# Attention layer and deformable layer on eight cores: the 1x1 projections in f32 instead of three f16 products, and two DMA groups issued at other places

### What is the reference?

```python
# x: (4, 256, 64, 64) f32; _bn is a scale and a shift per channel
# layer 0: area attention (8 heads of 32, 4 areas of 1024 pixels)
qkv = _bn(_conv(_gn(x), qkv_w), ...)            # 1x1: 256 -> 768 channels
q, k, v = ...                                   # by area and head
attn = softmax(einsum('bhdn,bhdm->bhnm', q, k) * 32 ** -0.5)
out = einsum('bhdm,bhnm->bhdn', v, attn)
pe = _bn(_conv(v_img, pe_w, pad=3, groups=256), ...)   # 7x7, per channel
x = x + _bn(_conv(out + pe, proj_w), ...)       # 1x1
# layer 1: deformable 3x3 convolution
h = _gn(x)
om = _conv2d(h, w_off, b_off)                   # 18 offsets and 9 masks per pixel
# each of the 9 taps samples h bilinearly at its own offset position
x = x + einsum('bcthw,oct->bohw', sampled * mask, w_dcn) + b_dcn
```

### What does the change do?

- Queries, keys and V: the f16 parts of weights and input are gone; weights and normalised input stay f32, and each product is one f32 matmul where there were three f16 ones. V's shift is one f32 product, too. The casts and subtractions that made the parts (on ScalarE, VectorE and GpSimd) are gone, and area 0 is normalised by ScalarE and VectorE, one half of the channels each.
- The zeros around the gather table are stored by 8 DMAs at the start of the attention block, from a zeroed buffer of that block, instead of in layer 1's first stage. The first copy into that buffer waits for them.
- The deformable weights are loaded ahead of the pixels' stores instead of behind them.

```diff
-            PRODUCTS = ((0, 0), (1, 0), (0, 1))
...
-                            elif j == 0:
-                                pe.wait_ge(s_xlo[0], KC)
-                        if m == 0 and n == 2:
-                            pe.wait_ge(s_xlo[0], KC * CH)
+                        if m == 0:
+                            pe.wait_ge(s_xna, c + 1)
+                            pe.wait_ge(s_xnv, c + 1)
...
                         for k in range(KC):
-                            for x, (wpart, part) in enumerate(PRODUCTS):
-                                mm = pe.matmul(qk_bank(m, n)[:, :],
-                                               wqk[:, wpart, k, (2 * g + t) * P:(2 * g + t + 1) * P],
-                                               src[:, part, k, c * 512:(c + 1) * 512],
-                                               start=k == 0 and x == 0, stop=k == KC - 1 and x == len(PRODUCTS) - 1)
+                            mm = pe.matmul(qk_bank(m, n)[:, :], wqk[:, k, (2 * g + t) * P:(2 * g + t + 1) * P],
+                                           src[:, k, c * 512:(c + 1) * 512], start=k == 0, stop=k == KC - 1)
...
                         for k in range(KC):
-                            for x, (wpart, part) in enumerate(PRODUCTS):
-                                mm = pe.matmul(dst[:, v * C:(v + 1) * C], xpart[a][:, part, k, at:at + P],
-                                               wvs[:, wpart, k, :], start=k == 0 and x == 0, stop=False)
-                        mm = pe.matmul(dst[:, v * C:(v + 1) * C], ones16[:, :], vsh[:, :], start=False, stop=True)
+                            pe.matmul(dst[:, v * C:(v + 1) * C], xnorm[a][:, k, at:at + P], wvs[:, k, :],
+                                      start=k == 0, stop=False)
+                        mm = pe.matmul(dst[:, v * C:(v + 1) * C], ones_v, vsh, start=False, stop=True)
...
# ScalarE, start of the attention block
                     for c in range(CH):
-                        sl = slice(c * 512, (c + 1) * 512)
-                        for k in range(KC):
-                            act.activation(xpart[0][:, 0, k, sl], xs[:, 0, k, sl], ACT.Identity,
-                                           bias=gn[:, 0, 2 * k + 1:2 * k + 2], scale=gn[:, 0, 2 * k:2 * k + 1]
-                                           ).then_inc(s_xhi0, 1)
+                        act.activation(xnorm[0][:, 0, c * 512:(c + 1) * 512], xs[:, 0, 0, c * 512:(c + 1) * 512],
+                                       ACT.Identity, bias=gn[:, 0, 1:2], scale=gn[:, 0, 0:1]).then_inc(s_xna, 1)
...
# VectorE, start of the attention block
                     for c in range(CH):
-                        sl = slice(c * 512, (c + 1) * 512)
-                        for k in range(KC):
-                            dve.tensor_scalar(normed[k][:, sl], xs[:, 0, k, sl], gn[:, 0, 2 * k:2 * k + 1],
-                                              gn[:, 0, 2 * k + 1:2 * k + 2], ALU.mult, ALU.add).then_inc(s_xs[0], 1)
-                        for k in range(KC):
-                            dve.wait_ge(s_xs[0], c * KC + k + 1)
-                            dve.wait_ge(s_xhi0, c * KC + k + 1)
-                            dve.tensor_tensor(xpart[0][:, 1, k, sl], normed[k][:, sl], xpart[0][:, 0, k, sl],
-                                              ALU.subtract).then_inc(s_xlo[0], 1)
+                        dve.tensor_scalar(xnorm[0][:, 1, c * 512:(c + 1) * 512], xs[:, 0, 1, c * 512:(c + 1) * 512],
+                                          gn[:, 0, 2:3], gn[:, 0, 3:4], ALU.mult, ALU.add).then_inc(s_xnv, 1)
...
# SyncE, start of the attention block
+                    put(0, 0, 1, GW, REC)
+                    put((GH - 1) * GW, 0, 1, GW, REC)
+                    put(GW + 2, 0, 1, W, C)
+                    put((GH - 2) * GW + 2, C, 1, W, C)
+                    for x in (0, 1, GW - 2, GW - 1):
+                        put(GW + x, 0, GW, GH - 2, REC)
...
# SyncE, layer 1's first stage
-                    sp.wait_ge(s_z0, 1)
-                    put(0, 0, 1, GW, REC)
...
+                    sp.dma_start(wds[:, :, :, :], wd).then_inc(s_wd, 16)
+                    sp.dma_start(bds[:, :], bd).then_inc(s_wd, 16)
                     for a in range(AREA):
                         sp.wait_ge(s_px, (a + 1) * HT)
...
                                 sp.dma_start(dst, pix[W * r:W * r + W, a, :, :]).then_inc(s_tab, 16)
-                    sp.dma_start(wds[:, :, :, :], wd).then_inc(s_wd, 16)
-                    sp.dma_start(bds[:, :], bd).then_inc(s_wd, 16)
                     sp.wait_ge(s_tab, 16 * 4 * AREA)
-                    sp.wait_ge(s_zd, 16 * 8)
```

More of the change, by code:

```diff
@@ L28 @@
 WS = 16.0
-LOW = 32
 PAIRS = H // 2
@@ L103, in build @@
         qk_d = nc.dram_tensor("queries_keys", (HG, 2, P, 2, AN), F16).ap()
-        xn_d = nc.dram_tensor("x_parts_later", (2, P, 2, KC, AN), F16).ap()
+        xn_d = nc.dram_tensor("x_parts_later", (2, P, KC, AN), F32).ap()
         pe_d = nc.dram_tensor("conv_of_values", (C, H * W), F32).ap()
@@ L157, in build, with norm_view @@
             "p (a k n) -> p a k n", a=AREA, k=KC)
-        wqk = sb(layer0, "wqk_parts", [P, 2, KC, 4 * P], F16)
-        wvs = sb(layer0, "wv_parts", [P, 2, KC, C], F16)
-        xhl = sb(layer0, "x_parts", [P, 2, KC, AN], F16)
+        wqk = sb(layer0, "wqk", [P, KC, 4 * P])
+        wvs = sb(layer0, "wvs", [P, KC, C])
+        xwork = sb(layer0, "x_work", [P, KC, AN])
         free = pr[:, :, :, :].rearrange("p r h n -> p (r h n)")
-        def parts_view(start):
-            return free[:, start:start + KC * AN].bitcast(F16).rearrange("p (t k n) -> p t k n", t=2, k=KC)
-        xpart = [parts_view(AREA * KC * AN), xhl, None, parts_view(0)]
+        def norm_view(start):
+            return free[:, start:start + KC * AN].rearrange("p (k n) -> p k n", k=KC)
+        xnorm = [norm_view(AREA * KC * AN), xwork, None, norm_view(0)]
         wpj = sb(layer0, "wpj", [P, KC, KC, P])
-        vsh = sb(layer0, "v_shift_parts", [P, C], F16)
+        yo = sb(layer0, "yo", [P, CH, 512])
+        dnm = sb(layer0, "dnm", [P, CH, 512])
+        vsh, ones_v = dnm[:, 0, 0:C], dnm[:, 1, 0:P]
         with ExitStack() as st:
-            wq32 = sb(st, "wqk", [P, KC, 4 * P])
-            wv32 = sb(st, "wvs", [P, KC, C])
-            vhigh = sb(st, "v_shift_high", [W, C], F16)
             allone = sb(st, "allone", [P, P])
@@ L180, in build @@
             prow = [pb(st, f"prow{n}", [P, 512]) for n in range(2)]
-            s_sh = sem("s_shift_high")
-            s_one, s_whi = sem("s_allone"), sem("s_weights_high")
+            s_one = sem("s_allone")
             s_wm, s_rows, s_scaled = sem("s_matrices"), sem("s_scales"), sem("s_matrices_scaled")
-            s_diag, s_wlo = sem("s_diagonals"), sem("s_weights_low")
+            s_diag = sem("s_diagonals")
             bst = sb(st, "bst", [P, AREA, KC, CH, 6])
@@ L199, in _ @@
                         if a == 1:
-                            sp.dma_start(wq32[:, :, :], wq.rearrange("p k o c -> p k (o c)")).then_inc(s_wm, 16)
-                            sp.dma_start(wv32[:, :, :], wv).then_inc(s_wm, 16)
+                            sp.dma_start(wqk[:, :, :], wq.rearrange("p k o c -> p k (o c)")).then_inc(s_wm, 16)
+                            sp.dma_start(wvs[:, :, :], wv).then_inc(s_wm, 16)
                     sp.dma_start(wpj[:, :, :, :], wp).then_inc(s_wpj, 16)
@@ L241, in _ @@
                         dve.wait_ge(s_rows, 1)
-                        dve.tensor_tensor(wq32[:, k, :], wq32[:, k, :], prow[0][:, :], ALU.mult).then_inc(s_scaled, 1)
+                        dve.tensor_tensor(wqk[:, k, :], wqk[:, k, :], prow[0][:, :], ALU.mult).then_inc(s_scaled, 1)
                         dve.wait_ge(s_rows, 2)
-                        dve.tensor_tensor(wv32[:, k, :], wv32[:, k, :], prow[1][:, 0:C], ALU.mult).then_inc(s_scaled, 1)
-                    ch.did(dve.memset(vsh[:, :], 0.0))
+                        dve.tensor_tensor(wvs[:, k, :], wvs[:, k, :], prow[1][:, 0:C], ALU.mult).then_inc(s_scaled, 1)
+                    ch.did(dve.memset(vsh, 0.0))
                     ch.wait()
[L248 to L251, removed]
+                    ch.did(dve.tensor_copy(vsh[0:1, :], prow[1][0:1, C:2 * C]))
                     area_stats(2)
@@ L262, in _ @@
                     gp.memset(allone[:, :], 1.0).then_inc(s_one, 1)
-                    for k in range(KC):
[L264 to L271, removed]
+                    gp.memset(yo[:, 0, :], 0.0)
                 @block.scalar
@@ L315, in build @@
             psum = sb(st, "psum", [P, SUM_BUFS, HQ, 512])
[L316 to L319, removed]
+            xnorm[2] = psum[:, SUM_BUFS - 1, :, :].rearrange("p h n -> p (h n)").rearrange("p (k n) -> p k n", k=KC)
             rec = sb(st, "rec", [P, 512 // HD])
             ones = sb(st, "ones", [P, HD])
-            ones16 = sb(st, "ones16", [P, P], F16)
             tb = [sb(st, f"toep{n}", [P, QUAD, 4, P]) for n in range(TR)]
@@ L329, in build @@
```

(87 more changed lines are left out.)

### What does the profiler show before the change?

How to read it: one execution, slowest core, us unless ns; L and a number is a source line. 1 busy time by engine, 2 the same in 40 slices (tenths; PEclk the granted TensorE clock), 3 DMA queues, 4 the chain that set the end, 5 groups by cost and what they waited for, 6 DMA issues and landing times. The chain is left out here.

```text
span 920.6 us, 15245 instructions; the slowest of 8 cores (891.5 to 920.6 us)
## 1 busy us (share of the span) xinstructions
PE 754.3 (82%) x5772; PEld 320.7 (35%) x5772; DVE 625.3 (68%) x959; ACT 500.8 (54%) x914; POOL 610.7 (66%) x275
## 2 busy tenths in 40 slices
PE   1697999999999999999979899692276766868756
PEld 0364333433333333433333323250133433334323
DVE  6799677777777776777744586712475866757854
ACT  1443677877778777877747674040243433334522
POOL 1660799999999999999967663000755755656840
PEclk9998999999999999999989998886598988889979
DMA  7347358868677786787875792089999899799890
GB/s 234 139 129 235 111 202 202 243 218 232 185 222 221 231 224 202 192 233 250 221 214 168 241 305 92 4 210 269 316 358 312 284 305 337 224 314 342 278 332 24
DMA packets 66672, 208.44 MB, mean 226 GB/s; under 512 B 8092, under 2 KB 25756, under 8 KB 56360
## 3 DMA queue, kind: packets, MB, share of 16 engines
q1 hardware_dynamic: 45864, 131.97, 48.7%
q0 software_dynamic: 20736, 75.51, 24.9%
HBM read 177.54 MB, written 29.78 MB: 225 GB/s over the span
## 5 line engine op out<-in xcount | busy, mean ns | idle before, releaser
L886 DVE TENSOR_REDUCE nmx<-ring 128x2 f32<-128x1024 f32 x256 | 301.2, 1217 | 115.8 <-PE ring L1149 115.7
L859 ACT ACTIVATE probs<-ring 128x512 f32<-128x512 f32 x512 | 316.7, 710 | 65.7 <-PE ring L1171 60.1
L695 POOL TENSOR_TENSOR psum<-probs 128x2048 f32<-128x2048 f32 x42 | 214.4, 5111 | 56.2 <-ACT probs L859 56.1
L1542 POOL DMA_INDIRECT arena<-gather_table,idc x144 | 159.9, 1110 | 128.9 <-DVE sm L1628 52.7
L1662 PE MATMUL pac<-smt,wds 128*128 128x512 f32 x288 | 148.5, 664 | 26.7 <-ACT smt L1557 24.8
L695 POOL TENSOR_TENSOR psum<-psum,probs 128x2048 f32<-128x2048 f32 x28 | 155.3, 5545 | 9.0 <-ACT probs L859 5.1
L1171 PE MATMUL ring<-q_stack,k_stack 98*128 98x512 f16 x512 | 138.3, 391 | 1.9 <-DVE nmx L886 1.9
L1557 ACT COPY smt<-ptr 128x512 f32<-128x512 f32 x72 | 41.9, 583 | 149.2 <-PE ptr L1674 76.8
L1185 PE MATMUL acc<-probs,v_odd_pairs 128*32 128x512 f32 x896 | 121.1, 613 | 0.2 <-ACT yo L805 0.2
L1614 DVE SCALAR_TENSOR_TENSOR arena<-arena,wtc 128x256 f32<-128x256 f32 x144 | 63.8, 480 | 83.3 <-ACT arena L1567 51.1
L1674 PE MATMUL ptr<-cst,sm 128*128 128x128 f32 x288 | 47.1, 291 | 75.5 <-DVE sm L1628 64.0
(11 more groups left out here) (193 smaller groups left out, 619.6 us busy)
## 6 DMA issues: line engine op xcount, KB each, us to landing
toep<-toe SPq DMA_DIRECT2D x61, 1024.0 KB, 6.0
gather_table<-probs SPq DMA_DIRECT2D x16, 512.0 KB, 9.1
q_stack<-queries_keys SPq DMA_DIRECT2D x24, 256.0 KB, 7.5
k_stack<-queries_keys SPq DMA_DIRECT2D x24, 256.0 KB, 10.9
probs<-xr SPq DMA_DIRECT2D x4, 1024.0 KB, 11.8
queries_keys<-qk_high SPq DMA_DIRECT2D x8, 512.0 KB, 7.4
queries_keys<-qk_low SPq DMA_DIRECT2D x8, 512.0 KB, 8.3
conv_of_values<-conv_out SPq DMA_DIRECT2D x16, 256.0 KB, 6.1
```

Of the source, the lines that this page charges most:

```text
L695: gp.tensor_tensor(total, part[0] if x == 1 else total, part[x], ALU.add).then_inc(s_add, 1)
L859: act.activation(pr[:, (m * STEPS + k) % RP, h, :], ring[:, S_BANK[m, n] % RING_BANKS, :], ACT.Exp, scale=1.0 / WS ** 2).then_inc(s_e, 1)
L886: dve.tensor_reduce(nmx[:, g, :, c].rearrange("p (h t) -> p h t", t=NT)[:, h:h + 2, t], ring[:, b:b + 2, :], AX.X, ALU.max, negate=True).t ...
L1542: gp.indirect_dma_start(gat[:, r, :, :].rearrange("p q c -> p (q c)"), None, tab, bass.IndirectOffsetOnAxis(ap=idc[:, e, u:u + 1], axis=0) ...
```

### How long did it take before?

| | before |
| --- | --- |
| time, median of 3 runs | 924.4 us |
| profiled execution: time, span of its slowest core | 922.4 us, 920.6 us |
| TensorE matmul (PE) busy | 754.3 us (82%) |
| VectorE (DVE) busy | 625.3 us (68%) |
| ScalarE (ACT) busy | 500.8 us (54%) |
| GpSimd (POOL) busy | 610.7 us (66%) |
| DMA traffic of the core | 208.44 MB, mean 226 GB/s |
| mean granted TensorE clock by core | 0.920 to 0.948 of full speed |

### Did it help?

The kernel now needs 2.9% more time.

The changed kernel took 965.83 us (median of 4 runs, 949.57 to 988.08), the kernel before 924.09 us in the same runs; the ratio is 1.0294, with a 95% interval of 1.0237 to 1.0351. It is slower by about 27 us. The profiled execution took 949.57 us.

What follows compares the result with a forecast made beforehand. The prediction took TensorE to bound the units, with VectorE's work holding up the start and DMA engines nearly full in layer 1's first stage. Gains of 11 + 5 + 3 = 19 us gave 905 us, range 893 to 919.

Steps and rivals of the forecast that it cites:

- TensorE sets the pace in the units: Units, 120 to 540 us: TensorE busy 406.17 of 420 us, so its time leaving shortens the span until GpSimd binds.
- the 48 f32 matmuls there cost at most 27.6 us and gain 9 to 15: Units, later queries and keys: 48 f32 matmuls replace 144 f16 ones of 36.5 us; 11 us of gain taken.
- the start becomes 5 us shorter: Start: side-by-side normalisations save 2 to 3 us, shorter first projections and no wait for V's shift about as much again.
- V's products get cheaper and pay little: Start: V's products get cheaper but pay little, because the row maxima behind them stay with VectorE.
- The wait ahead of the first projection: Start: TensorE waits 4.97 us for VectorE's low parts; two normalisations side by side were to remove 2 to 3 us.
- the two DMA moves gain 3 us: Layer 1's first stage: moved border stores and earlier weights relieve the DMA engines, partly delaying pixels' stores; 3 us gain.
- the granted clock might fall in the units: Units: shorter TensorE bursts might lower the clock from 0.98 to 0.92, adding some 27 us; chance of slower overall 0.06.
- the three terms of the sum: Forecast gains: 11 us from the units' queries and keys, 5 us at the start, 3 us from the DMA moves.

### Why was the prediction wrong?

The forecast was 905 us, about 19 us faster; the kernel came out about 27 us slower, by 1.0294 times (1.0237 to 1.0351).

The main cause: an f32 matmul of queries, keys or V costs TensorE about as much as four f16 matmuls of the same shape (1.02 us for f32 in the units, 0.25 us for one f16), and the change puts one of them where there were three f16 ones, on the engine that binds. With the f32 projections alone, and neither DMA moved, cores 4 to 7 took 925.4 us where the kernel before took 896.4; with the two DMA moves alone they took 895.0. A fourth f16 product added to the three of the kernel before, with no new f32 matmul, took them to 914.6.

- That TensorE sets the pace in the units, so that what leaves it leaves the span: right. With half of the queries' and keys' matmuls left out there, 20.8 us of its busy time went, and the stretch from the first to the last score fell from 474.9 to 452.5 us.
- That the 48 f32 matmuls there cost at most 27.6 us and gain 9 to 15: wrong, and this is the step that failed. The price was taken from a row of the projection behind the attention that reads x16 and 9.2 us, as 0.575 us for one f32 matmul. But that row's code makes 4 tiles of 2 matmuls on the buffer, so 8: the trace gives each f32 matmul two records, and its price is twice that. The 48 matmuls stand as 96 records and 48.8 us, where the 144 f16 ones took 36.5. The stretch from the first to the last score grew by 8.5 us between the two profiled executions, and by 12.4 between f32 alone and the moves alone on one chip. With four f16 products in place of three, 192 records took 46.8 us, and the stretch came within 2.5 us of that with f32.
- On that price the Trainium skill, in the page FP8 and Floating Point Precision, section TensorE Precision Notes, says that true f32 makes four passes through the array, one for each pairing of the high and low parts. The trace agrees: 48.8 us for f32 beside 46.8 us for four f16 products of the same operands.
- That the start becomes 5 us shorter, and that V's products get cheaper and pay little: wrong by the same price. The wait ahead of the first projection did shrink, from 4.97 to 3.10 us, by 1.9 us where 2 to 3 were forecast. But the first queries and keys went from 14.2 to 18.1 us. V's products went from 25.6 to 34.3 us and its shift, a bias row, from 8.8 to 19.0 us busy, so that from 40 to 88 us TensorE was busy for 48.00 of 48 us where it had been for 40.24, and VectorE, which had been the fuller engine there (45.16 us) with its row maxima, now waited for it. TensorE's idle time there, 7.8 us, was less than the work that came. The first score came at 103.7 us where it was 89.4. With half of V's products left out of the changed kernel the first score came at 92.0 us; with the shift alone back in f16, at 95.0.
- That the two DMA moves gain 3 us: not seen in the whole time (927.64 us with them alone, 927.33 without). The border's stores went from layer 1's first stage as forecast, and the deformable weights' load no longer holds up the first gathers: ScalarE had the first of them 5.0 to 5.6 us after its issue, where it took 8.3 to 9.0 with the load behind the stores. But ahead of the stores the load has its price, too: from the first turn of pixels to the first gather 45.7 us passed with the moves alone, and 44.7 without. What is left, some 2 us, is less than the last stage differs from execution to execution, so a gain is neither shown nor ruled out.
- That the granted clock might fall in the units, named as the strongest way to end slower: it is not what made the kernel slower. With f32 alone all eight cores had 0.99 or 1.00 from 120 to 540 us, where the kernel before had 0.98 to 1.00, and the loss is there.

So of the three terms of the sum two had the wrong sign from one misread row, and the third is too small to be seen.

### What carries over to other kernels?

Before a price is read from a group's busy time and count, count the calls in the code: an f32 matmul stands as two records here, and 160 matmul calls of the projections in place of 416 were still 35 us more TensorE time, summed over their groups. One f32 product in place of a three-product f16 split was a loss in both places of this kernel, where TensorE binds and where it nearly does; whether it pays where the work of splitting binds was not tried. And a load that is moved from behind a stage's stores to ahead of them is to be looked at on both sides: here the first gathers behind got their data some 3 us sooner, the stage itself took 1 us longer, and the whole time showed neither.

### What did the runs show of the hardware that was not expected?

In the profiled execution of the changed kernel, cores 6 and 7 had a granted clock of 0.81 from 40 to 190 us, in all slices of 10 us in which TensorE was busy throughout but one (0.74 on core 6 from 120 to 130 us), between the two levels of 1.2 and 2.4 GHz; from 200 us on they had 1.00 again. Cores 4 and 5 of the same die had 1.00 from 50 to 90 us. The first score of cores 6 and 7 came at 116.2 and 114.5 us where that of the other six came at 102.2 to 103.7 us. Core 6, from 50 to 90 and from 110 to 190 us (columns as for the stretches above):

```profile
50.00:90.00 40.00, 40.00 (x158) 26.66 (x157) 23.19 (x22) 8.84 (x18) 0.00 (x0) 0.81 0.40 100
110.00:190.00 80.00, 75.57 (x616) 26.81 (x609) 51.89 (x52) 44.01 (x83) 49.59 (x11) 0.80 0.46 151
```

With f32 alone, neither DMA moved, all eight cores had 1.00 from 50 to 90 us, and cores 4 to 7 lost 29.0 us, so this is no part of the main cause. What brought it on in that execution stays open.
